# One comparison of two tensors for a round's one-hots, in place of one comparison a tile, in a graph layer

### What is the reference?

```python
h = jnp.maximum(_layernorm(x, axis=-1), 0.0)
row, col = src, dst
msg = jnp.concatenate([h[col], edge_attr], axis=1)
m = jax.nn.relu(msg @ W1a.T + b1a) @ W1b.T + b1b
sums = jax.ops.segment_sum(m, row, num_segments=n_nodes)
counts = jax.ops.segment_sum(jnp.ones(...), row, num_segments=n_nodes)
agg = sums / jnp.maximum(counts, 1.0)[:, None]
z = jax.nn.relu(jnp.concatenate([h, agg], axis=1) @ W2a.T + b2a) @ W2b.T + b2b
out = x + (jnp.concatenate([z, h], axis=1) @ Wr.T + br)
```

### What does the change do?

`oh2[:, r % 2, t, :]` is made for all tiles of the round by one `tensor_tensor` with `is_equal`. Its first operand is `marks` repeated over the tiles (a step of 0 in the middle dimension), its second the mark of each tile's row repeated over the 125 columns (a step of 0 in the innermost dimension). The semaphore is raised once a round, as before.

```diff
                 dve.wait_ge(s_rows[sum_no[r] % RR], loads_of_ring(r))
-                for t in range(m * TB[ph]):
-                    last = V.tensor_scalar(oh2[:, r % 2, t, :], marks[:], rows[:, sum_no[r] % RR, t, MARK:ONE], None, ALU.is_equal)
-                last.then_inc(S["oh2"], 1)
+                n = m * TB[ph]
+                V.tensor_tensor(oh2[:, r % 2, 0:n, :], marks[:].unsqueeze(1).to_broadcast((128, n, BN)),
+                                rows[:, sum_no[r] % RR, 0:n, MARK:ONE].to_broadcast((128, n, BN)), ALU.is_equal).then_inc(S["oh2"], 1)
```

### Where does the old version spend its time?

How to read it: one execution, slowest core, us unless ns; L and a number is a source line. 1 busy time by engine, 2 the same in 40 slices (tenths; PEclk the granted TensorE clock), 3 DMA queues, 4 the chain that set the end, 5 groups by cost and what they waited for, 6 DMA issues and landing times.

```text
span 734.9 us, 9578 instructions
## 1 busy us (share of the span) xinstructions
PE 492.9 (67%) x3133; PEld 430.1 (59%) x3133; DVE 325.2 (44%) x1306; ACT 281.4 (38%) x524; POOL 362.9 (49%) x406
## 2 busy tenths in 40 slices
PE   6445167919759488586675846739857787594886
PEld 4344157808557385475665746628747686484775
DVE  7576034304415245133441332616345564373985
ACT  3127156525437345273541652604243253100044
POOL 4766733642735726437354372656673556554000
PEclk9667669958969789597676987959877988697999
DMA  8976835414517238175532653946986677454641
GB/s 189 312 211 178 226 112 146 137 49 145 168 50 230 86 93 266 36 211 155 176 117 70 188 167 97 318 143 195 290 265 195 226 223 259 137 166 134 178 130 47
DMA packets 62323, 123.48 MB, mean 168 GB/s; under 512 B 9369, under 2 KB 33374, under 8 KB 62270
## 3 DMA queue, kind: packets, MB, share of 16 engines
q1 hardware_dynamic: 49598, 91.25, 42.7%
q0 software_dynamic: 12672, 31.58, 12.7%
HBM read 71.53 MB, written 51.25 MB: 167 GB/s over the span
## 4 chain that ended last, share of the span: by engine, by line
PE 50%; issue 25%; DVE 10%; ACT 7%; another core or an unknown queue 7%; DMA 1%; SPq 0%; ACTq 0%; DVEq 0%
PE bank L1252 21%; PE bank L1232 10%; PE bank L1261 9%; DVE oh L771 3%; PE bank L1204 2%; PE bank L1182 2%; ACT eo L1046 2%; ACT pay L1058 1%; PE bank L1285 1%; DMA rows<-slots_dram 1%; PE bank L1282 1%; ACT eo L1051 1%; ACT pw L1019 1%; DVE slot_t L646 1%
## 5 line engine op out<-in xcount | busy, mean ns | idle before, releaser
L565 POOL DMA_INDIRECT slots_dram<-pay,pos_i x300 | 292.4, 975 | 158.1 <-issue 91.4
L1252 PE MATMUL bank<-rows,oh 128*125 128x130 f32 x1100 | 181.8, 315 | 110.7 <-issue 89.8
L1252 PEld LDWEIGHTS bank<-rows,oh 128*125 128x125 f32 x1100 | 161.2, 221 | 129.4 <-issue 127.8
L1232 PE MATMUL bank<-pw,eo 128*128 128x128 f32 x856 | 133.6, 313 | 34.2 <-issue 32.0
L1232 PEld LDWEIGHTS bank<-pw,eo 128*128 128x128 f32 x856 | 124.6, 226 | 45.6 <-issue 45.5
L548 POOL DMA_INDIRECT pairs_dram<-pay,pos_c x64 | 65.1, 1017 | 149.9 <-DVE pos_c L748 135.3
L797 DVE TENSOR_TENSOR sums<-sums,bank 125x390 f32<-125x390 f32 (+2 forms) x58 | 29.2, 503 | 212.7 <-remote 152.5
L771 DVE TENSOR_SCALAR oh<-marks,rows 128x125 f32<-128x125 f32 x550 | 114.1, 289 | 1.7 <-DMA rows<-slots_dram 0.6
L1046 ACT ACTIVATE eo<-dstb,minus_lane 64x256 f32<-64x256 int32 x190 | 85.1, 494 | 48.7 <-DMA dstb<-in_dst 24.6
L1261 PE MATMUL bank<-hid,xch 116*128 116x131 f32 (+1 forms) x512 | 71.9, 297 | 17.9 <-ACT pay L1058 9.2
L1035 ACT ACTIVATE pay<-bank 128x1024 f32<-128x1024 f32 (+1 forms) x37 | 37.2, 1007 | 112.7 <-remote 65.8
(11 more groups left out here) (196 smaller groups left out, 353.4 us busy)
## 6 DMA issues: line engine op xcount, KB each, us to landing
rows<-slots_dram SPq DMA_DIRECT2D x24, 864.0 KB
dstb<-in_dst SPq DMA_DIRECT2D x54, 256.0 KB
eo<-in_edges_T SPq DMA_DIRECT2D x54, 256.0 KB
rows<-pairs_dram SPq DMA_DIRECT2D x12, 864.0 KB
slots_dram<-zeros SPq DMA_DIRECT2D x9, 756.0 KB
slots_dram<-pay,pos_i POOLq DMA_INDIRECT x300
rows<-slots_dram SPq DMA_DIRECT2D x8, 432.0 KB
rows<-slots_dram SPq DMA_DIRECT2D x16, 216.0 KB
```

The costliest lines, as they stand in the source:

```text
L565: pool.indirect_dma_start(out=slots_dram[:, :], out_offset=bass.IndirectOffsetOnAxis(ap=pos_i[:, u, k:k + 1], axis=0), in_=pay[:, u, k, :] ...
L1232: last = T.matmul(bank[:, 2 * (g % 2) + k // 4, (k % 4) * HID:(k % 4 + 1) * HID], eo[:, u, k * 128:(k + 1) * 128], pw[:, g % WB, a, :], st ...
L1252: last = T.matmul(o[0:BN, v * SW:(v + 1) * SW], oh2[:, r % 2, n, :], rows[:, sum_no[r] % RR, n, 0:SW], start=(t == 0), stop=(t == TB[ph] - ...
```

### What were the times without the change?

| | before |
|---|---|
| median of 3 runs (lowest to highest) | 735.15 us (731.13 to 740.37) |
| profiled execution: time, span | 736.59 us, 734.9 us |
| TensorE matmul busy | 492.9 us (67%) |
| TensorE weight load busy | 430.1 us (59%) |
| GpSimd busy | 362.9 us (49%) |
| VectorE busy | 325.2 us (44%) |
| ScalarE busy | 281.4 us (38%) |
| mean granted TensorE clock | 0.803 of full speed |

### What did the forecast say?

TensorE's matmuls and gaps were taken to bound the kernel to about 560 us, then TensorE and VectorE's chain of waits for the last 135 us. 735.15 less 6 gave 729 us, between 717 and 741.

### Faster or slower?

The edit saved 5.3% of the run time.

| | before | after |
|---|---|---|
| median of 10 runs each on one chip (lowest to highest) | 739.47 us (731.13 to 744.42) | 699.18 us (694.33 to 706.95) |
| ratio, with its 95% interval | | 0.9471 [0.9423, 0.9519] |
| profiled execution: time, span | 736.59, 734.9 us | 693.91, 692.2 us |
| TensorE matmul busy | 492.9 us | 472.6 us |
| GpSimd busy | 362.9 us | 388.7 us |

The account below looks back on a forecast made before the run.

Parts of the forecast that it names:

- VectorE's work: VectorE's comparisons in the 67 rounds: 1.02 ns an element, 1.70 us for 12 tiles, about 81 us in all, 33 less.
- What the change is worth on the path: The comparison's 3% of the chain of waits, about 22 us, shortened in the ratio 81 of 114, gives 6.4 us back.
- the gaps between them: Up to about 560 us, gaps between TensorE's matmuls, with the matmuls, are the limit; VectorE has spare time there.
- The tail: Last 135 us, left-over rounds and tail: the comparison has 10.0% of the chain there, 13.5 of its 22 us.
- The strongest way to the other side: Two-tensor comparisons and GpSimd's scatters hold each other up, half a microsecond in each of 67 rounds, near 752 us; slower 0.06.
- The trace speaks against a large effect: Against a large hold-up between VectorE and GpSimd: two-tensor comparison from SBUF alone and multiplication reading PSUM both took 585 ns.

### Why the kernel became 5.3% faster where about 1% was forecast

**The main cause.** The kernel took 699.18 us where it took 739.47, a ratio of 0.9471 [0.9423, 0.9519]. Most of it does not come from VectorE's shorter work, but from the kind of the instruction. With 550 comparisons of two tensors, one for each tile as before, VectorE was as busy (115.1 us in this line against 114.1) and issued as many instructions (1306), and the kernel already took 0.9563 [0.9466, 0.9661] of the time (six runs of 706.74 to 723.84 us against 19 of 738.82 to 760.57), at a mean granted clock of 0.799 (before 0.803). What is left, about 1%, would be VectorE's 33 us, but the two intervals overlap. When that time was put back by a reduction behind the one long comparison, the ratio was 0.965 [0.9497, 0.9803]. By these two differences, an estimate, VectorE's time is worth 1 to 2%, some 7 to 13 us, and the kind of the instruction some 30.

**How a slower scatter makes the kernel faster.** A comparison of two tensors in SBUF holds up GpSimd's scatters. Scatters that overlapped a comparison took 1.48 us, the others 0.98; with the comparison of one tensor and a scalar it was 1.00 and 0.98. That cost GpSimd 25.7 us of busy time in all. GpSimd had these to spare, since it waits for TensorE in every turn of the main loop. TensorE, on the other hand, falls behind while GpSimd scatters in an unbroken row. In a turn near 190 us of the kernel before, the second of two rounds of 24 matmuls, whose one-hots were ready at 195.5 us, took until 215 us with nothing that held it; with the change both rounds passed in 5.50 us and 16 of the 32 matmuls of the units, which GpSimd scatters next, right behind them, while the comparisons held two scatters (1.99 and 1.97 us). GpSimd's idle time for the units fell from 13.31 to 4.39 us in that turn, and its idle time before all scatters fell by 54.6 us. Four such turns went from 188.2 to 168.9 us; with short two-tensor comparisons by tile they took 165.3.

**What ties the gain to the broken row.** With the old comparison kept and GpSimd made to pause twice for 1.2 us early in each row of scatters, a turn in which VectorE compares nothing lost its gap: TensorE, which had stood idle for 14.61 us there, went on, GpSimd's wait for the units fell from 16.59 to 3.35 us, and they came 25.7 us after the row began, in place of 36.5. So in that turn a break in the row was enough, without any comparison. That kernel as a whole took 0.9959 [0.9905, 1.0012], as it gained 13.9 us up to the end of the four turns and lost 17.1 behind them, where the pauses went on.

Three more runs bound this. With the old comparison and GpSimd waiting for the one-hots ahead of a pair's second scatter, TensorE passed the 48 matmuls in 5.87 us and the idle time fell from 13.31 to 5.41 us, but the wait itself cost GpSimd as much, and the kernel ended at 0.993 [0.9868, 0.9991]. With the one-hots made twice, by two tensors and then by scalar, VectorE worked 80 us more than before and the kernel still took 0.9903 [0.9841, 0.9964]. And with VectorE's time put back behind the long comparison the 48 matmuls passed in 5.88 us, but only 4 of the units' matmuls behind them, and GpSimd still waited 9.22 us. So it counts how far TensorE gets before it falls behind, and no run without a two-tensor comparison reached the whole gain.

**VectorE's work: right.** The price of 1.02 ns an element from the two-tensor operations of 4 and 416 elements (163 and 585 ns) held at 1500 elements: forecast 1.70 us a round and 81 us in all, measured 1.72 and 81.8.

**What the change is worth on the path: wrong, the step that failed.** The prediction took the comparison's share of the chain of waits, 3% or 22 us, shortened it in the ratio 81 to 114, and got 6.4 us. For VectorE's own time that was about right: the differences above give 7 to 13 us. But it was the only term of the sum. What a two-tensor instruction does to GpSimd, and through GpSimd's rows to TensorE, stood at nothing there and was named only as a way to be slower; it is the larger part of the gain, about 4.4% with the comparisons by tile. The prediction had seen the matmuls "and the gaps between them" as the limit up to 560 us and taken the gaps as given. The chain charges late matmuls to TensorE and to "issue", not to an engine that disturbs another without a semaphore, so VectorE's share could not price them. In the kernel before, the line of the one-hot matmuls has 110.7 us of idle time ahead of it, 89.8 of it with no releaser; after it has 32.7 and 17.7:

```profile
L1252 PE MATMUL bank<-rows,oh 128*125 128x130 f32 x1100 | 181.8, 315 | 110.7 <-issue 89.8
```

```profile
L1252 PE MATMUL bank<-rows,oh 128*125 128x130 f32 x1100 | 146.6, 291 | 32.7 <-issue 17.7
```

(The first is before, the second after; the columns are busy us, mean ns, and idle time ahead.) Most of this moved to other lines: the units' matmuls (L1261) have 32.2 us without a releaser after, where they had 1.7. Over all lines TensorE's idle time without a releaser fell from 144.6 to 123.7 us. So this idle time told where to look, but its size did not tell what there was to gain.

**The tail: right in kind.** Shortening 13.5 us of chain in the ratio 81 to 114 gave 3.9 us for the last 135 us. The stretch behind the last scatter, where GpSimd is silent, went from 63.9 to 50.4 us, 13.5 less. Most of that is rounds that had already been done, since 158 one-hot matmuls were left there in place of 200. With VectorE's time put back behind the comparison 164 were left and the stretch took 55.7 us; put back ahead of it, 152 and 55.6. By these single executions VectorE's shorter work is worth about 5 us there, near the forecast, and the other 8 come from rounds that were done earlier.

**The strongest way to the other side: its mechanism came, with the other sign.** Feared were half a microsecond in each of 67 rounds (33 us) by which comparison and scatters hold each other up, and an end near 752 us. The hold-up of the scatters came, 25.7 us of GpSimd's time, and went with a faster kernel. The Trainium skill ("SBUF — State Buffer", section "SBUF: two separate sides") states that a VectorE operation with two inputs from SBUF and a GpSimd operation that reads SBUF exclude each other. The trace agrees for one side: overlapped scatters took 1.48 us against 0.98, while comparisons that began inside a scatter kept their 1.71 to 1.75 us.

**"The trace speaks against a large effect": wrong.** The prediction had compared a two-tensor comparison that reads SBUF alone with a multiplication that reads PSUM, found both at 585 ns, and concluded that little is held up. That looked at VectorE; it is GpSimd's instruction that is stretched. The same trace had it: 8 of the 13 scatters beside that comparison took 1.35 to 1.46 us, and none of the 18 beside operations with one operand in PSUM more than 1.06.

**What stays open.** By which path a row of scatters makes TensorE late was not shown. VectorE isn't needed for it: with VectorE idle for 19.13 us, TensorE's next matmul came after 14.61 us without a releaser. The DMA engines were not full (30% of their time in the row of scatters near 190 us). The Trainium skill ("SBUF — State Buffer", section "SBUF: two separate sides") says that TensorE, ScalarE and VectorE's own ports never wait on anyone there. No run here shows waits at the ports; what the trace shows is that TensorE's results were taken up to 14 us after their recorded end. That `tensor_scalar` beside a scatter adds to the lateness is not shown: in the kernel with pauses TensorE passed the 48 matmuls in 5.90 us beside the old comparisons. Why the two-tensor comparisons let TensorE get further than pauses or a wait of GpSimd do was not isolated.

### What carries over to other kernels?

A share of the chain of waits prices an engine's own work, not what its instructions do to others: before a change of an instruction's kind, look for long idle time without a releaser on the bounding engine, ask which other engine is at work then, and look at how long the other engines' instructions take beside one of that kind. An instruction that holds up an engine with time to spare can speed the kernel up, so the sign of a hold-up is read from who waits for whom. To part the kind of an instruction from its duration, change the kind alone and keep count and busy time, as the comparison by tile did. And read an experiment turn by turn: the pauses changed nothing in the whole time, yet in one turn they cut GpSimd's wait from 16.59 to 3.35 us.

### What did the runs show of the hardware that was not expected?

- TensorE's matmuls can come one at a time, and their results late, while GpSimd issues indirect scatters in an unbroken row. Results recorded as ended at 192.04 us were taken by ScalarE at 206.01 us. In the turn near 190 us this began 1 to 2 us into the row of scatters, and with the change, where comparisons of two tensors held two scatters, 9 to 10 us into it. Two pauses of 1.2 us early in a row, with no comparison in the turn, took away an idle time of 14.61 us.
- Comparisons of two f32 tensors in SBUF of only 125 elements hold scatters up as one of 1500 does (1.40 and 1.48 us against 0.98), and a scatter can be held through a row of them (2.73 us). A scatter that began while the long comparison ran ended 0.83 or 0.84 us behind its end, 38 times out of 38. Operations of two tensors with one operand in PSUM do not hold scatters (0.95 to 1.06 us). Comparisons of one tensor and a scalar, equally long (289 ns against 281) and equally many, do not (1.00 us).
- One comparison of 125 elements costs VectorE about the same with one tensor as with two: 114.1 and 115.1 us for 550.
